# Moving two variances from VectorE to ScalarE and reordering the expert products in a fused attention and mixture-of-experts kernel

### What is the reference?

```
h = token features @ projection                       # 32 batches x 512 positions x 64
v_prev = layernorm(h)
x_t    = normalise(0.97 * x_state + relu(v_prev @ Dx.T))      # 256 wide
a_star = einsum('bdn,bn->bd', rho, x_t)
y_t    = relu(_ln(a_star) @ Dy.T) * relu(x_t)
v_star = _ln(y_t @ E.T)                                # z, then its variance
rho_t  = 0.97 * rho + _ln(v_prev)[:, :, None] * x_t[:, None, :]
h = h + v_star                                         # residual
xn = (h - mean(h)) * rsqrt(var(h) + 1e-5) * gamma + beta
w  = softmax of the two largest of xn @ Wr + br
h  = h + sum over 8 experts of w_e * (gelu(xn @ W1[e] + b1[e]) @ W2[e] + b2[e])
```

### What was edited?

The variance of z is now summed by four ScalarE squares that read PSUM, with the epsilon part from a single VectorE instruction; the residual reads z from PSUM. h is kept centred in place, so the variance of h is four ScalarE squares as well, and GpSimd adds the mean back afterwards. On TensorE, expert_out(0) stands ahead of values, expert_out(1) between values and y_core, and hidden(4) behind y_core. On GpSimd add_pairs(1) stands between the two scales.

```diff
 GpSimd
-                pool.tensor_tensor(ub_t[:], h_of(b), wide(mean_h0[:, bass.ds(b * C, C)], D), ALU.subtract)\
+                pool.tensor_tensor(h_of(b), h_of(b), wide(mean_h0[:, bass.ds(b * C, C)], D), ALU.subtract)\
...
             def z_scale(b):
-                pool.wait_ge(dv_var_z, b + 1)
-                pool.tensor_tensor(t_z[:, 3, :], t_z[:, 2, :], power[:], ALU.pow).then_inc(po_z_scale, 1)
+                pool.wait_ge(ac_z_sq, C * (b + 1))
+                pool.wait_ge(dv_eps, b + 1)
+                pool.tensor_tensor(z_var[:], z_sq[:], eps_a[:], ALU.add).then_inc(po_z_var, 1)
+                wait(pool, dv_h, C * b)
+                pool.wait_ge(po_z_var, b + 1)
+                pool.tensor_tensor(z_scaling[:], z_var[:], power[:], ALU.pow).then_inc(po_z_scale, 1)
             def centred(b):
-                pool.wait_ge(dv_h, b + 1)
+                pool.wait_ge(ac_h_sq, C * (b + 1))
+                pool.tensor_tensor(h_var[:], h_sq[:], eps_sq[:], ALU.add).then_inc(po_h_var, 1)
                 wait(pool, po_xc, b)
-                pool.tensor_tensor(h_scale[:], t_h[:, 2, :], power[:], ALU.pow).then_inc(po_h_scale, 1)
-                pool.tensor_tensor(xc_t[:], h_of(b), wide(h_mean[:], D), ALU.subtract).then_inc(po_xt, 1)
+                pool.wait_ge(po_h_var, b + 1)
+                pool.tensor_tensor(h_scale[:], h_var[:], power[:], ALU.pow).then_inc(po_h_scale, 1)
...
-                pool.tensor_tensor(xc[:], xc_t[:], wide(h_scale[:], D), ALU.mult).then_inc(po_xc, 1)
+                pool.tensor_tensor(xc[:], h_of(b), wide(h_scale[:], D), ALU.mult).then_inc(po_xc, 1)
+            def mean_back(b):
+                pool.wait_ge(po_xc, b + 1)
+                pool.tensor_tensor(h_of(b), h_of(b), wide(mean_h0[:, bass.ds(b * C, C)], D), ALU.add)\
+                    .then_inc(po_h, 1)
...
                 if res:
                     z_scale(i - 1)
+                if done:
+                    add_pairs(i - 4, 1)
+                if res:
                     centred(i - 1)
                 if done:
-                    add_pairs(i - 4, 1)
                     add_halves(i - 4)
                     add_experts(i - 4)
                 if ahead:
                     centred_input(i + 1)
                 if res:
                     centred_low(i - 1)
+                    mean_back(i - 1)
                 if ahead:
                     weighted_input(i + 1)
 ScalarE
-            def z_copy(b):
+            def z_square(b):
                 act.wait_ge(pe_z, b + 1)
-                wait(act, dv_h, b)
-                act.activation(zv_sb[:], az_zv, ACT.Copy).then_inc(ac_z, 1)
+                wait(act, po_z_var, b)
+                for c in range(C):
+                    act.activation(z_squares[:, c * D:(c + 1) * D], z_rows_ps[:, c * D:(c + 1) * D], ACT.Square, scale=D ** -0.5,
+                                   accum_out=z_sq[:, c:c + 1]).then_inc(ac_z_sq, 1)
+            def h_square(b):
+                act.wait_ge(dv_h, C * (b + 1))
+                wait(act, po_h_var, b)
+                for c in range(C):
+                    act.activation(h_squares[:, c * D:(c + 1) * D], h_all[:, bass.ds(b * C * D + c * D, D)], ACT.Square,
+                                   scale=((1.0 + EPS) / D) ** 0.5,
+                                   accum_out=h_sq[:, c:c + 1]).then_inc(ac_h_sq, 1)
...
                 if att:
                     off_diagonal(i, 1)
+                if res:
+                    h_square(r)
                 if mlp:
                     gelu(k, 1)
...
                     z_T(i)
-                    z_copy(i)
+                    z_square(i)
 VectorE: z_stats, z_halves, z_parts, z_var, h_stats, h_halves, h_parts, h_var are gone
             def finish(b):
                 dve.wait_ge(pe_fold, b + 1)
+                dve.wait_ge(po_h, b + 1)
...
+            def z_eps(b):
+                dve.wait_ge(pe_var, b + 1)
+                wait(dve, po_z_var, b)
+                dve.scalar_tensor_tensor(eps_a[:], var_a, EPS, dec[:, C:2 * C], ALU.mult, ALU.add).then_inc(dv_eps, 1)
+            def residual(b):
                 dve.wait_ge(po_z_scale, b + 1)
+                dve.wait_ge(pe_z, b + 1)
                 for c in range(C):
                     h = h_all[:, bass.ds(b * C * D + c * D, D)]
-                    s.done(dve.scalar_tensor_tensor(h, z_sb[:, c, :], t_z[:, 3, c:c + 1], h, ALU.mult, ALU.add))
+                    dve.scalar_tensor_tensor(h, z_rows_ps[:, c * D:(c + 1) * D], z_scaling[:, c:c + 1], h, ALU.mult,
+                                             ALU.add).then_inc(dv_h, 1)
...
                 if att:
                     diagonal(i, 0)
                 if res:
-                    z_var(r, n)
+                    residual(r)
                 if att:
                     diagonal(i, 1)
-                if res:
-                    residual(r, n)
...
                     weigh(k, 1, 1 - side)
+                if att:
+                    z_eps(i)
 TensorE
             def values(b):
...
-                wait(pe, ac_z, b)
+                wait(pe, dv_h, C * b)
...
             def z_out(b):
                 pe.wait_ge(dv_y, 2 * NK * (b + 1))
+                pe.wait_ge(dv_eps, b + 1)
...
                     hidden(k, 3, 1 - side)
                     if ending:
                         expert_out(k, 0)
-                    hidden(k, 4, 1 - side)
+                    if not att:
+                        hidden(k, 4, 1 - side)
                     if ending:
                         hidden(k, 5, 1 - side)
+                    else:
+                        expert_out(k, 0)
...
                     values(i)
...
                 if mlp:
-                    if not ending:
-                        expert_out(k, 0)
+                    expert_out(k, 1)
                 if att:
                     y_core(i)
-                if mlp:
-                    expert_out(k, 1)
+                if mlp and att:
+                    hidden(k, 4, 1 - side)
                 if rt:
...
                     weights_T(t)
```

More of the change, by code:

```diff
@@ L49 @@
 EXP_MASK = 0x7F800000
-N_RES = 23
 TRIPLES = B // 3
@@ L174, in program @@
         pm = over(parts_flat, 9 * S, CAUSAL)
-        ub, ub_t = over(same_flat, 2 * S, C, D), over(same_flat, 2 * S + C * D, C, D)
+        ub = over(same_flat, 2 * S, C, D)
         aT, a_sq, ones_d = sb("aT", [P, 2 * P]), sb("a_sq", [P, 2 * P]), sb("ones_d", [P, 2, 2])
@@ L179, in program @@
         zT_sb = sb("zT_sb", [P, 2 * P])
[L180 to L185, removed]
+        eps_a = sb("eps_a", [P, C])
+        z_sq, z_var, z_scaling = sb("z_sq", [P, C]), sb("z_var", [P, C]), sb("z_scaling", [P, C])
+        h_sq, h_var, h_scale = sb("h_sq", [P, C]), sb("h_var", [P, C]), sb("h_scale", [P, C])
+        h_squares, eps_sq = sb("h_squares", [P, C * D]), sb("eps_sq", [P, C])
+        xc = sb("xc", [P, C, D])
         x_p, xT = sb("x_p", [P, C, 2 * D], F16), [sb("xT_even", [P, S], F16), sb("xT_odd", [P, S], F16)]
@@ L234, in program @@
         ac_gelu, ac_tanh, ac_wT = sem("ac_gelu"), sem("ac_tanh"), sem("ac_wT")
-        ac_z, pe_zT, ac_zT = sem("ac_z"), sem("pe_zT"), sem("ac_zT")
+        ac_z_sq, ac_h_sq, pe_zT, ac_zT = sem("ac_z_sq"), sem("ac_h_sq"), sem("pe_zT"), sem("ac_zT")
         dv_x, dv_diag, dv_y, dv_h = sem("dv_x"), sem("dv_diag"), sem("dv_y"), sem("dv_h")
+        dv_eps = sem("dv_eps")
         dv_relu, dv_sum = sem("dv_relu"), sem("dv_sum")
         dv_gap, dv_w, dv_tm, dv_out, dv_lg = sem("dv_gap"), sem("dv_w"), sem("dv_tm"), sem("dv_out"), sem("dv_lg")
-        dv_var_z = sem("dv_var_z")
-        res_steps, mlp_steps = sem("res_steps"), sem("mlp_steps")
+        mlp_steps = sem("mlp_steps")
         pool_steps = sem("pool_steps")
         dv_passed = sem("dv_passed")
-        po_in, po_ub, po_xt, po_xc = sem("po_in"), sem("po_ub"), sem("po_xt"), sem("po_xc")
+        po_in, po_ub, po_xc, po_h = sem("po_in"), sem("po_ub"), sem("po_xc"), sem("po_h")
+        po_z_var, po_h_var = sem("po_z_var"), sem("po_h_var")
         po_xl, po_half, po_acc, po_sum = sem("po_xl"), sem("po_half"), sem("po_acc"), sem("po_sum")
@@ L254, in program @@
         ly_y = ly[:, 256:512]
-        az_zv = az[:, 0:C * D + C]
+        z_rows_ps, var_a, z_squares = az[:, 0:C * D], az[:, C * D:C * D + C], az[:, C * D:2 * C * D]
         feat_bank, h0_bank = [bank[0], bank[6]], [bank[1], bank[7]]
@@ L370, in _ @@
             pool.memset(power[:], -0.5).then_inc(pool_steps, 1)
-            pool.wait_ge(pool_steps, 1)
+            pool.memset(eps_sq[:], EPS * EPS).then_inc(pool_steps, 1)
+            pool.wait_ge(pool_steps, 2)
             pool.wait_ge(zeroed, 1)
@@ L405, in centred_input @@
                     pool.wait_ge(h0_in, NG)
-                wait(pool, po_ub, b)
-                pool.tensor_tensor(ub_t[:], h_of(b), wide(mean_h0[:, bass.ds(b * C, C)], D), ALU.subtract)\
+                pool.tensor_tensor(h_of(b), h_of(b), wide(mean_h0[:, bass.ds(b * C, C)], D), ALU.subtract)\
```

(31 more changed lines are left out.)

### What did one profiled run look like?

One profiled execution on the slowest core, in us unless ns is written; L12 is line 12 of the kernel. 1 busy time (PEld: TensorE's weight loads), 2 busy tenths in 40 slices (PEclk: granted clock), 3 DMA queues, 4 the chain that ended last, 5 costly groups with the idle time before them and its releaser, 6 DMA issues.

```text
span 730.4 us, 17830 instructions
## 1 busy us (share of the span) xinstructions
PE 660.2 (90%) x4452; PEld 383.6 (53%) x4488; DVE 628.8 (86%) x2596; ACT 399.5 (55%) x873; POOL 361.8 (50%) x375
## 2 busy tenths in 40 slices
PE   1583997988999999999999999999999999999986
PEld 0462774444555555555555555555555555555532
DVE  4998888868889988999999999999999999988764
ACT  6971995012555555555555555555555555555544
POOL 2000004823355656565666666666666665665452
PEclk9999998999999999999999999999999999999999
DMA  7200000001535444444443444444444444443333
GB/s 211 87 0 1 0 0 1 36 30 44 109 93 115 97 106 114 96 94 94 94 94 94 94 94 94 94 95 94 95 108 102 105 102 106 100 113 80 71 67 80
DMA packets 61292, 60.37 MB, mean 83 GB/s; under 512 B 21796, under 2 KB 56724, under 8 KB 60756
## 3 DMA queue, kind: packets, MB, share of 16 engines
q1 hardware_dynamic: 58836, 59.34, 34.0%
q10 hardware_dynamic: 2240, 0.73, 0.5%
q0 software_dynamic: 192, 0.01, 0.0%
HBM read 55.18 MB, written 4.89 MB: 82 GB/s over the span
## 4 chain that ended last, share of the span: by engine, by line
PE 50%; DVE 21%; issue 11%; POOL 10%; ACT 4%; DVEq 1%; DMA 1%; POOLq 0%; SPq 0%; ACTq 0%; another core or an unknown queue 0%
PE bank L1447 11%; PE bank L1342 9%; PE bank L1437 4%; PE bank L1438 4%; PE bank L1400 4%; PE bank L1354 3%; POOL feat_parts L440 3%; DVE skill_rows L1072 3%; PE bank L1381 3%; POOL t_z L419 2%; PE bank L1248 2%; POOL h_scale L425 2%; PE bank L1199 2%; PE bank L1237 2%; ACT skill_rows L580 2%
## 5 line engine op out<-in xcount | busy, mean ns | idle before, releaser
L580 ACT ACTIVATE skill_rows<-bank,b1T,w_scale 128x512 f32<-128x512 f32 x256 | 198.3, 780 | 49.6 <-PE bank L1438 48.4
L1342 PE MATMUL bank<-feat_parts 128*128 128x256 f32 (+3 forms) x512 | 162.1, 441 | 2.1 <-ACT feat_parts L553 0.9
L1447 PE MATMUL bank<-skill_rows,w_sb 128*64 128x256 f32 x1024 | 130.1, 387 | 0.0
L1342 PEld LDWEIGHTS bank<-feat_parts 128*128 128x128 f32 x512 | 86.8, 190 | 40.0 <-issue 17.2
L440 POOL TENSOR_TENSOR feat_parts<-skill_rows 128x512 f32<-128x512 f32 x62 | 78.8, 1271 | 35.1 <-DVE feat_parts L937 25.7
L425 POOL TENSOR_TENSOR h_scale<-t_h,power 128x4 f32<-128x4 f32 x32 | 32.4, 1011 | 117.8 <-DVE t_h L1015 117.8
L1447 PEld LDWEIGHTS bank<-skill_rows,w_sb 128*64 128x64 f32 x1024 | 69.3, 138 | 40.7 <-ACT skill_rows L580 9.5
L937 DVE TENSOR_TENSOR_SCAN feat_parts<-same,feat_parts 128x512 f32<-128x512 f32 x62 | 89.1, 1477 | 0.0
L419 POOL TENSOR_TENSOR t_z<-t_z,power 128x4 f32<-128x4 f32 x32 | 32.5, 1017 | 76.4 <-DVE t_z L984 76.4
L943 DVE TENSOR_TENSOR feat_parts<-bank,mask_sb 128x128 f32<-128x128 f32 x128 | 36.7, 287 | 32.1 <-PE bank L1342 31.9
L1072 DVE SCALAR_TENSOR_TENSOR skill_rows<-bank,b2T,feat_parts 128x256 f32<-128x256 f32 x128 | 54.2, 474 | 9.4 <-issue 4.7
(11 more groups left out here) (266 smaller groups left out, 1260.4 us busy)
## 6 DMA issues: line engine op xcount, KB each, us to landing
skill_rows<-w_d SPq DMA_DIRECT2D x32, 512.0 KB, 6.2
feat_parts<-w_d SPq DMA_DIRECT2D x32, 512.0 KB, 6.1
same<-factor_d SPq DMA_DIRECT2D x31, 512.0 KB, 4.3
skill_rows<-skill_row_d SPq DMA_DIRECT2D x4, 1024.0 KB, 7.7
out<-o_sb SPq DMA_DIRECT2D x32, 128.0 KB, 4.1
w_sb<-in_L_ffn_W ACTq DMA_DIRECT2D x2, 256.0 KB
w_d<-wT SPq DMA_DIRECT2D x32, 16.0 KB, 1.4
table_k<-table_d SPq DMA_DIRECT2D x9, 2.5 KB
```

The source lines that it names most:

```text
L580: act.activation(hid[:, e, :], h_bank[e % 2][:, :], ACT.Gelu, bias=b1T[:, e:e + 1], scale=w1_scale[:, e:e + 1]).then_inc(ac_gelu, 1)
L1342: last = pe.matmul(n_bank[sc % 2][:, 0:WIDE[sc]], xs[:, k, sc * P:(sc + 1) * P], xs[:, k, sc * P:S], start=(k == 0), stop=(k == NK - 1))
L1447: last = pe.matmul(z_bank[q % 2][n * D:(n + 1) * D, at:at + S // 2], w2_sb[:, e, :], hid[:, e, n * (S // 2):(n + 1) * (S // 2)], start=Tru ...
```

### How fast was the old version?

| | kernel before |
|---|---|
| median of 3 runs | 732.06 us |
| span of the profiled execution | 730.4 us |
| PE busy | 660.2 us (90%) |
| DVE busy | 628.8 us (86%) |
| ACT busy | 399.5 us (55%) |
| POOL busy | 361.8 us (50%) |
| 300 to 400 us: PE, DVE, ACT, POOL busy | 97.84, 90.82, 55.74, 60.94 us |
| granted TensorE clock from 200 to 660 us | 1.00 |

### What did the forecast say?

The prediction took a ring from the Dy product through VectorE's scans to the next scores as the bound. 732 us plus 14.5 us over 29 turns, minus 4 us for filling and draining, gave about 742 us, range 728 to 757.

### Did it help?

New time over old: 0.9843, so faster.

The changed kernel takes 720.5 us (median of 4 runs, 720.38 to 721.5) against 732.1 us before: ratio 0.9843, 95% interval 0.9829 to 0.9856. It is 11.6 us faster, where 742 us was forecast.

What follows compares the result with a forecast made beforehand.

Steps and rivals of the forecast that it cites:

- The ring: In the loop, VectorE's work from the Dy product to the scans releases the next scores; 6.77 us, VectorE hardly idle.
- TensorE's part: Second expert pair, 1.01 us, moves ahead of the Dy product, fifth hidden product behind; Dy product ends 0.57 us later.
- 0.3 us of stalls: TensorE's small waits ahead of values, including the fifth hidden product's for its bank, could go: about 0.3 us a turn.
- 0.15 us for the squares of h: Four ScalarE squares ahead of the second gelu, 1 us or more together, delay the fourth hidden product by 0.15 us.
- what follows it on VectorE is no shorter: VectorE's stretch behind the Dy product loses no instruction and gains z_eps, about 0.1 us; a turn gains 0.67 us.
- fill and drain: Outside the steady loop, where the chain z, variance, residual, h is bare, the change gives back about 4 us.
- 29 turns: The loop turns charged with 0.5 us more each, 14.5 us in all.
- the other side: Scans have more slack, TensorE alone sets the turn, gelu and fold waits (0.2 us a turn) go: 723 us; faster 0.2.

### Why was the prediction wrong?

**What was said of the bound.** The Dy product on TensorE releases a row on VectorE (gates, weighing of the second expert pair, next scan inputs, scans), and the scans release the next scores, the first products of a turn. That row was to set the turn. It did not, in the kernel before. Of the 6.77 us between the Dy product's end and the next scores in the turn read, and 7.05 us in the next, TensorE's own work is about 6.53 us: so much lies there in three other runs that keep TensorE's old order, with pairs of scans of 2.33 us and of 2.56 us alike. The rest is mainly TensorE's wait at the fold, the product that takes in GpSimd's last add of the experts' sum. It started 0.05 to 0.06 us behind that add in 23 of 24 turns. The scans held the scores up by 0.06 us in every second turn and not at all in the others. That they ended just before the scores in the turn read was taken for a cause. The ring does exist as a second limit: in the changed kernel, with GpSimd's weighted input held until it stood beside the scans, the scores waited for the scans in every turn, and the kernel took 731.5 us instead of 720.5.

**What was said of TensorE's part.** The second expert pair in front of the Dy product was to cost 0.57 us, less 0.3 us of stalls, plus 0.15 us for the squares of h: 0.42 us from the scores' start to the Dy product's end. Measured in one turn each: 10.45 us before (392.37 to 402.82), 10.87 us after (385.98 to 396.85), 0.42 us. In the other kind of turn before it was 10.59 us, so that the difference is 0.28 us there. The parts came out as 0.20 us for the order, by the kernel with TensorE's old order put back (10.67 us), and 0.22 us for the squares, the lengthening of the stretch ahead of the fourth hidden product. This step held in kind and nearly in size; that the sum agrees to 0.01 us is luck.

**The step that failed: "what follows it on VectorE is no shorter".** The stretch from the Dy product to the next scores was to be VectorE's row, 6.87 us; it takes 6.22. Two things were wrong in it. First, the stretch was charged to VectorE where TensorE was waiting for the fold's sum. That wait and TensorE's own work there, which shrinks from 6.53 to 6.22 us when the second expert pair leaves the stretch, are what changed. Secondly, the forecast kept the scans at their old length. Two scans took 3.13 us in the turn read, because GpSimd's x_p (the low half of the normalised x) and weighted input stood beside them; alone they take 2.33. The forecast looked at which instructions the change takes off VectorE and never asked where GpSimd's instructions would come to stand. Either part of the change frees the scans: 1204 ns each with the move of GpSimd's add alone in the kernel before, 1197 ns with the variances alone.

**The main cause of the 11.6 us** is that TensorE no longer waits for GpSimd's sum at the fold. In the kernel before, GpSimd's adds stood behind a wait of 3.8 us for the variance of h, and the last of them ended as TensorE stood at the fold; the changed kernel puts one 1.27 us add ahead of that wait, and the sum is there 3.44 us early. By the starts of TensorE's products, mean of the turns from 215 to 640 us, from the hidden product ahead of the fold to the one behind it took 1.02 us before and takes 0.65 us: 0.37 us a turn. TensorE's new order gives 0.11 us more, shorter stalls elsewhere about 0.1, and the squares of h take 0.22. The turn went from 17.44 to 17.09 us.

**What kept the gain from being lost again** is where GpSimd's SBUF instructions fall in VectorE's row, as three more limits stood close behind. Moving the add alone in the kernel before took the fold's wait away and freed the scans, and gave nothing, 731.2 us: the residual, with both operands in SBUF, rose from 280 to 489 ns for each of its four instructions, and TensorE waited 0.33 us a turn for the mask products behind it. The variances alone made the kernel slower, 741.2 us: the scale of h came earlier, and GpSimd's three adds fell on the routing, whose 4-column multiplication went from 164 to 1281 ns, so that the gates came 1.29 us behind the Dy product. One wait that held those adds until the routing was done gave 724.0 us. The variances and the move of the add together, in TensorE's old order and with a residual that reads PSUM, gave 723.6 us, and TensorE's new order the rest, 720.5 us. There the scans, 1199 ns each against 1535 ns before, have 0.02 us to spare: stretched by 0.37 us a pair, they lengthen the turn by 0.35 us.

**What was said of fill and drain**, 4 us back beside 29 turns, can be compared only roughly: outside the 24 turns the change gave 3.1 us, 2.2 ahead of them and 0.9 behind, and the other turns that the forecast counted are in it.

**What was said of the other side**, that TensorE alone sets the turn and its waits for gelu and for the fold's sum go, 723 us, was the right mechanism and got a chance of 0.2 for faster. Its 0.2 us a turn for these waits was too small, as the fold's alone was 0.37. TensorE is busy for 98.79 of 100 us now, against 97.84.

**What stays open.** No run takes the fold's wait away with the scans at their old length, so how much the change would have gained then isn't measured. The trace of the scans held up again, at 17.44 us a turn, speaks for next to nothing. Which of TensorE's small stalls make up the 0.11 us of the new order wasn't followed up.

### What carries over to other kernels?

An instruction that ends just before the next one starts isn't thereby what the next one waits for. Look for the pair whose distance is the same small number in every turn: here the fold stood 0.05 us behind GpSimd's sum in turns of both lengths, while the scores stood 0.11 and 0.67 us behind the scans. And read two turns of a loop in a row before taking one for the period.

Before moving work off VectorE, lay GpSimd's row beside VectorE's, and mark every VectorE instruction with two SBUF inputs, and short ones with a single SBUF input like the multiplication here. Each of them can cost the full length of the GpSimd instruction beside it, however small it is itself. Let GpSimd's elementwise work stand beside VectorE instructions that read PSUM; a wait that holds GpSimd back may then make the kernel faster.

### What did the runs show of the hardware?

- A VectorE multiplication of 128x4 from SBUF took 1282 ns beside a GpSimd add of 1.27 us and 170 ns when that add was held back. The Trainium skill, "SBUF — State Buffer", section "Who interferes with whom", says that the later of the two is fully blocked until the first is done; this case agrees: the multiplication started 0.01 us behind the add and ended 0.02 us behind it.
- The same section says that a VectorE instruction with at most one SBUF input doesn't contend, outside of the fast modes. Here too: the residual took 277 ns with z in PSUM and 489 ns with z in SBUF, each beside a GpSimd add of 1.27 us.
- Not every long GpSimd instruction held VectorE up. In the kernel before, the power of 128x4 lasted 1.02 us, and both one-hot instructions ran within it in 0.29 us, though they read two SBUF tensors; beside the scaling of h (0.62 us) they took 0.71 us in the changed kernel. Spans of GpSimd are rough, so this is seen, not tested. Timeline of the kernel before, then of the changed one:

```profile
399.90 1.02 POOL L425 TENSOR_TENSOR h_scale<-t_h,power 128x4 f32<-128x4 f32 x1 [3.80 <-DVE t_h L1015]
...
400.63 0.29 DVE L1044 TENSOR_TENSOR pick<-dec,top_i 128x32 f32<-128x32 f32 x2
```

```profile
410.25 0.71 DVE L1028 TENSOR_TENSOR pick<-dec,top_i 128x32 f32<-128x32 f32 x2
410.29 0.62 POOL L433 TENSOR_TENSOR xc<-h_all,h_scale 128x256 f32<-128x256 f32 x1 [0.26 <-POOL h_scale L430]
```

- A ScalarE square of 128x64 with an accumulated sum took 221 ns on the mean from PSUM, followed by a read of the accumulator of 0.17 to 0.20 us that overlaps the next square: four squares with their reads took 0.93 us (403.27 to 404.20).
